# Expert 1's weight block sums move from GpSimd to VectorE's count stage, and expert 2's sums start later

## The edit

For expert 1, VectorE makes the four block sums, one behind each of the count blocks 4 to 7. ScalarE makes expert 1's high parts in three pieces behind the evictions of count blocks 35, 37 and 39. VectorE takes the low parts of T1 and T2 ahead of its last column sum. GpSimd no longer sums for expert 1, and its sums of expert 2 wait until all ten evictions of expert 0 are done (`acc_step`).

```diff
--- before.py
+++ after.py
@@ -438,8 +438,7 @@
                 w = stage[e % 2][:, :].rearrange("p (k f) -> p k f", k=KD)
                 b11, b12, b21, b22 = w[:, 0:2, 0:H], w[:, 0:2, H:D], w[:, 2:4, 0:H], w[:, 2:4, H:D]
                 pool.wait_ge(we_in[e % 2], 16 * (e // 2 + 1))
-                if e > 1:
-                    pool.wait_ge(wb_lo_done, BLOCKS * (e - 1))
+                pool.wait_ge(wb_lo_done, BLOCKS * (e - 1))
                 nc.gpsimd.tensor_tensor(t_sum[:, T1 - T1, :, :], b12, b11, ALU.subtract).then_inc(t_added, 1)
                 nc.gpsimd.tensor_tensor(t_sum[:, T3 - T1, :, :], b22, b12, ALU.subtract).then_inc(t_added, 1)
                 pool.wait_ge(t_added, 4 * (e - 1) + 1)
@@ -464,7 +463,6 @@
 
             pool.wait_ge(win_out, NW)
             nc.gpsimd.memset(split[:, 2 * KD * N:2 * KD * N + 4], 0.0).then_inc(s_pads, 1)
-            block_sums(1)
             pool.wait_ge(r_done, TILES)
             for total in s_sum:
                 nc.gpsimd.memset(total[:, :, :, R:128], 0.0).then_inc(s_pads, 1)
@@ -473,6 +471,7 @@
             pool.wait_ge(y_done, TILES)
             nc.gpsimd.memset(be_3[:, :], 0.0).then_inc(bias_zeroed, 1)
             nc.gpsimd.memset(w_t[:, :], 0.0).then_inc(bias_zeroed, 1)
+            pool.wait_ge(acc_step, TILES)
             for e in range(2, EXP):
                 block_sums(e)
 
@@ -562,30 +561,34 @@
                     block_out(LAST_SLOT[k])
             rectified(TILES - 1)
 
+            def high_blocks(e, n):
+
+                w = stage[e % 2][:, :].rearrange("p (k f) -> p k f", k=KD)
+                hi = wb_hi[e % 2]
+                if n == 0:
+                    act.wait_ge(we_in[e % 2], 16 * (e // 2 + 1))
+                    if e == 2:
+                        act.wait_ge(exp_done, TILES)
+                    if e > 2:
+                        act.wait_ge(product_done, PRODUCT["P4", PAIRS * (e - 2) - 1])
+                    nc.scalar.activation(hi[:, B11, :, :], w[:, 0:2, 0:H], ACT.Copy, scale=WSCALE).then_inc(wb_hi_done, 1)
+                if n == 1:
+                    nc.scalar.activation(hi[:, B21:B22 + 1, :, :].rearrange("p q k f -> p k q f"),
+                                         w[:, 2:4, :].rearrange("p k (q f) -> p k q f", q=2), ACT.Copy, scale=WSCALE).then_inc(wb_hi_done, 1)
+                if n == 2:
+                    act.wait_ge(t_added, 4 * e)
+                    nc.scalar.activation(hi[:, T1:T4 + 1, :, :], t_sum[:, :, :, :], ACT.Copy, scale=WSCALE).then_inc(wb_hi_done, 1)
+
             for w in range(max(LAST_SLOT.values()) + 1, NW):
                 block_out(w)
+                if w in (35, 37, 39):
+                    high_blocks(1, (w - 35) // 2)
                 if w == 30:
                     act.wait_ge(we_in[0], 16)
                     nc.scalar.activation(we_hi, stage[0][:, :], ACT.Copy, scale=WSCALE).then_inc(we_hi_done, 1)
                 if w == 32:
                     act.wait_ge(wg_in, 32)
                     nc.scalar.activation(wg_2[:, :, 0:G1], wg_sb[:, :, :], ACT.Copy, scale=WSCALE).then_inc(wg_hi_done, 1)
-            def high_blocks(e):
-
-                w = stage[e % 2][:, :].rearrange("p (k f) -> p k f", k=KD)
-                hi = wb_hi[e % 2]
-                act.wait_ge(we_in[e % 2], 16 * (e // 2 + 1))
-                if e == 2:
-                    act.wait_ge(exp_done, TILES)
-                if e > 2:
-                    act.wait_ge(product_done, PRODUCT["P4", PAIRS * (e - 2) - 1])
-                nc.scalar.activation(hi[:, B11, :, :], w[:, 0:2, 0:H], ACT.Copy, scale=WSCALE).then_inc(wb_hi_done, 1)
-                nc.scalar.activation(hi[:, B21:B22 + 1, :, :].rearrange("p q k f -> p k q f"),
-                                     w[:, 2:4, :].rearrange("p k (q f) -> p k q f", q=2), ACT.Copy, scale=WSCALE).then_inc(wb_hi_done, 1)
-                act.wait_ge(t_added, 4 * e)
-                nc.scalar.activation(hi[:, T1:T4 + 1, :, :], t_sum[:, :, :, :], ACT.Copy, scale=WSCALE).then_inc(wb_hi_done, 1)
-
-            high_blocks(1)
             act.wait_ge(g_done, TILES)
             for a, z in G_PARTS:
                 nc.scalar.activation(g_sb[:, :, a * R:z * R], g_view[:, :, a * R:z * R], ACT.Copy).then_inc(g_out, 1)
@@ -634,7 +637,8 @@
             act.wait_ge(w_hi_done, 1)
             nc.scalar.activation(w_3[:, :, 0:2 * EXP].rearrange("p t (r e) -> p t r e", r=2),
                                  w_hi[:, :, :].unsqueeze(2).broadcast_to([R, TILES, 2, EXP]), ACT.Copy).then_inc(w_3_ready, 1)
-            high_blocks(2)
+            for n in range(3):
+                high_blocks(2, n)
             act.wait_ge(be_in, 48)
             nc.scalar.activation(be_hi, be_in3, ACT.Copy).then_inc(be_hi_done, 1)
             act.wait_ge(bias_zeroed, 2)
@@ -642,7 +646,8 @@
                 act.wait_ge(w_turned, g + 1)
                 nc.scalar.activation(w_t[0:KB, a * R:z * R], ps_spare[0:KB, 0:(z - a) * R], ACT.Copy).then_inc(w_t_ready, 1)
             for e in range(3, EXP):
-                high_blocks(e)
+                for n in range(3):
+                    high_blocks(e, n)
 
             for u in range(UNITS - PAIRS, UNITS):
                 for name, i in (("P3", 2 * (u % PAIRS)), ("P4", 2 * (u % PAIRS) + 1)):
@@ -790,10 +795,29 @@
                     dve.wait_ge(a_summed, i - 1)
                 nc.vector.tensor_tensor(a_sum, a_t[0] if i == 1 else a_sum, a_t[i % 3], ALU.add).then_inc(a_summed, 1)
 
+            def block_sum(q):
+
+                w = stage[1][:, :].rearrange("p (k f) -> p k f", k=KD)
+                b11, b12, b21, b22 = w[:, 0:2, 0:H], w[:, 0:2, H:D], w[:, 2:4, 0:H], w[:, 2:4, H:D]
+                if q == T1:
+                    dve.wait_ge(we_in[1], 16)
+                    nc.vector.tensor_tensor(t_sum[:, T1 - T1, :, :], b12, b11, ALU.subtract).then_inc(t_added, 1)
+                if q == T3:
+                    nc.vector.tensor_tensor(t_sum[:, T3 - T1, :, :], b22, b12, ALU.subtract).then_inc(t_added, 1)
+                if q == T2:
+                    dve.wait_ge(t_added, 1)
+                    nc.vector.tensor_tensor(t_sum[:, T2 - T1, :, :], b22, t_sum[:, T1 - T1, :, :], ALU.subtract).then_inc(t_added, 1)
+                if q == T4:
+                    dve.wait_ge(t_added, 3)
+                    nc.vector.tensor_tensor(t_sum[:, T4 - T1, :, :], b21, t_sum[:, T2 - T1, :, :], ALU.subtract).then_inc(t_added, 1)
+
+            SUM_AT = {4: T1, 5: T3, 6: T2, 7: T4}
             for w in range(NW):
                 compare(w)
                 if w in NORM_AT:
                     first_norm(NORM_AT[w])
+                if w in SUM_AT:
+                    block_sum(SUM_AT[w])
                 if w >= 3 * WPT + 1 and (w - 1) % WPT == 0:
                     column_sum((w - 1) // WPT - 2)
             column_sum(TILES - 2)
@@ -814,10 +838,10 @@
                                                scalar=WSCALE, in1=wb_hi[e % 2][:, q, :, :],
                                                op0=ALU.mult, op1=ALU.subtract).then_inc(wb_lo_done, 1)
 
-            for q in (B11, B21, B22):
+            for q in (B11, B21, B22, T1, T2):
                 low_block(1, q)
             column_sum(TILES - 1)
-            for q in (T1, T2, T3, T4):
+            for q in (T3, T4):
                 low_block(1, q)
             nc.vector.tensor_reduce(be_mask[:, :], ident[0:KB, EXP:2 * EXP], AX_X, ALU.add).then_inc(mask_ready, 1)
             dve.wait_ge(deg_done, 1)
```

## The computation

```python
edge_index = jnp.stack([src, dst])
x = x + _L0_gnn_ref(_layernorm(x, axis=-1), edge_index, W1, b1, W2, b2)
# _L0_gnn_ref: h = relu(x @ W1 + b1) @ W2 + b2
#              return h + segment_sum(h[col], row, num_segments=h.shape[0])
x = x + _L0_ffn_ref(_layernorm(x, axis=-1)[None], W_gate, b_gate, W_thr, b_thr, W_exp, b_exp)[0]
# _L0_ffn_ref: weights[t, e] from a softmax gate less a threshold, normalised
#              ex_out = einsum('td,edf->etf', x, W_exp) + b_exp[:, None, :]
#              results = einsum('etf,te->tf', ex_out, weights)
```

## Where the time went without the edit

| what | value |
|---|---|
| median of three runs | 375.62 us (374.36 to 378.45) |
| profiled execution, its own time | 375.82 us |
| profiled span | 374.0 us |
| busy: TensorE, VectorE, ScalarE, GpSimd | 354.1, 320.9, 128.0, 61.9 us |
| stretch 76 to 131 us (count stage): TensorE, VectorE, ScalarE busy of 55.00 | 53.89, 53.60, 33.05 us |
| granted TensorE clock, 142 to 144, 146 to 150, 152 to 156 us | 1.00, 0.50, 1.00 |
| ScalarE conversion of a 128x2048 tile in the count stage (block 30), mean of one | 1.90 us |
| ScalarE eviction of a count block and the positions behind it | 0.38 and 0.71 us |

### Profiler output for the unedited kernel

One profiled execution on the slowest core, in us unless ns is written; L12 is line 12 of the kernel. 1 busy time (PEld: TensorE's weight loads), 2 busy tenths in 40 slices (PEclk: granted clock), 3 DMA queues, 4 the chain that ended last, 5 costly groups with the idle time before them and its releaser, 6 DMA issues.

```text
span 374.0 us, 7335 instructions
## 1 busy us (share of the span) xinstructions
PE 354.1 (95%) x2542; PEld 270.7 (72%) x2542; DVE 320.9 (86%) x561; ACT 128.0 (34%) x224; POOL 61.9 (17%) x87
## 2 busy tenths in 40 slices
PE   2899999999999988999979999999999999999995
PEld 2677787656656635466746888888888888888884
DVE  6699986999999999798789788888888888888764
ACT  5834354656576433377830312003021030110000
POOL 6000000000000070063680005040050410500000
PEclk9999999999999997999999999999999999999999
DMA  8970010222222250003000003030030300000133
GB/s 220 211 248 25 16 41 28 76 70 74 83 71 82 83 161 0 0 0 119 4 0 0 2 2 112 3 107 7 2 115 0 98 18 0 3 2 0 36 119 124
DMA packets 16273, 22.06 MB, mean 59 GB/s; under 512 B 2188, under 2 KB 9235, under 8 KB 16236
## 3 DMA queue, kind: packets, MB, share of 16 engines
q1 hardware_dynamic: 15820, 21.05, 19.1%
q10 hardware_dynamic: 416, 0.53, 0.6%
HBM read 12.77 MB, written 2.56 MB: 41 GB/s over the span
## 4 chain that ended last, share of the span: by engine, by line
PE 78%; DVE 11%; issue 4%; DMA 2%; DVEq 2%; ACT 1%; POOL 1%; ACTq 0%; POOLq 0%
PE ps_g L1196 10%; PE ps_g L1198 10%; PE ps_g L1197 10%; PE ps_g L1046 9%; PE ps_w L1084 8%; DVE split L766 4%; PE ps_g L1122 3%; PE ps_g L1032 3%; PE ps_a L1196 2%; DMA x_sb<-in_x_dram 2%; PE ps_a L1198 2%; PE ps_a L1197 2%; PE ps_w L1196 2%; PE ps_w L1198 2%; PE ps_w L1197 2%
## 5 line engine op out<-in xcount | busy, mean ns | idle before, releaser
L766 DVE TENSOR_TENSOR split<-places,keys 125x1536 f16<-125x1536 int16 (+2 forms) x125 | 91.1, 794 | 7.0 <-PE ps_w L1084 4.2
L920 DVE SCALAR_TENSOR_TENSOR x_sb<-ps_g,weight_s,x_sb 125x256 f32<-125x256 f32 (+1 forms) x142 | 75.1, 546 | 19.6 <-PE ps_g L1198 18.4
L1196 PE MATMUL ps_g<-wb_hi,places 128*128 128x256 f16 x212 | 57.8, 273 | 0.1
L1197 PE MATMUL ps_g<-wb_lo,places 128*128 128x256 f16 x212 | 57.8, 273 | 0.0
L1198 PE MATMUL ps_g<-wb_hi,r_sb 128*128 128x256 f16 x212 | 57.8, 273 | 0.0
L1084 PE MATMUL ps_w<-split 125*128 125x250 f16 x402 | 53.9, 270 | 2.3 <-DVE split L766 1.8
L1084 PEld LDWEIGHTS ps_w<-split 125*128 125x128 f16 x402 | 36.8, 97 | 20.8 <-DVE split L766 8.3
L1046 PE MATMUL ps_g<-late,r_sb 125*128 125x512 f32 (+3 forms) x120 | 50.5, 527 | 0.5 <-DMA late<-counts 0.5
L1196 PE MATMUL ps_g<-wb_hi,split 128*128 128x256 f16 x142 | 38.7, 273 | 0.0
L1197 PE MATMUL ps_g<-wb_lo,split 128*128 128x256 f16 x142 | 38.7, 273 | 0.0
L1198 PE MATMUL ps_g<-wb_hi,split 128*128 128x256 f16 x142 | 38.7, 273 | 0.0
(11 more groups left out here) (219 smaller groups left out, 679.7 us busy)
## 6 DMA issues: line engine op xcount, KB each, us to landing
stage<-in_L_ffn_W_exp_dram SPq DMA_DIRECT2D x8, 1024.0 KB, 5.7
late<-counts SPq DMA_DIRECT2D x50, 122.1 KB
x_sb<-in_x_dram SPq DMA_DIRECT2D x5, 448.0 KB, 11.4
out_dram<-x_sb SPq DMA_DIRECT2D x10, 224.0 KB
w_sb<-in_L_gnn_W_dram SPq DMA_DIRECT2D x2, 512.0 KB, 10.1
out_dram<-x_sb ACTq DMA_DIRECT2D x10, 26.0 KB
b_sb<-in_L_gnn_b_dram SPq DMA_DIRECT2D x1, 250.0 KB
x_sb<-in_x_dram ACTq DMA_DIRECT2D x1, 208.0 KB
```

Of the source, the lines that this page charges most:

```text
L766: nc.vector.tensor_tensor(hot[hot_at(w, p)][:, 0:n, :].rearrange("p c (k x j) -> p (c k) x j", k=SEGS, j=2), places[w % WPT][:, 0:n, :].re ...
L920: nc.vector.scalar_tensor_tensor(out=x_sb[:, i, a:z], in0=bank[0:R, at:at + z - a], scalar=weight_s[:, expert_of(u), i:i + 1], in1=x_sb[:, ...
L1196: nc.tensor.matmul(out_cols, hi_x, wb_hi[par][:, q, k, :], start=(opens and k == 0), stop=False, skip_group_check=True)
L1197: nc.tensor.matmul(out_cols, hi_x, wb_lo[par][:, q, k, :], start=False, stop=False, skip_group_check=True)
```

## A guess before measuring

TensorE, busy 95% of the span, sets the end; the change pays only where it waits for VectorE. 375.6 - 1.2 - 2.3 + 0.4 + 0.3 = 372.8 us, shaded to 372.5 for the clock, range 370.6 to 374.4.

## Measured

The edit saved 1.6% of the run time.

The changed kernel takes 369.84 us (median of four runs, 369.64 to 371.14), the kernel before 375.1 us beside it (four runs, 374.36 to 378.45); over 38 later executions the kernel before has a median of 375.86 us. The ratio is 0.9842, 95% interval 0.9802 to 0.9883. The profiled span is 368.2 us where it was 374.0.

A forecast was written before the change was run, and what follows sets the result against it.

The forecast's parts named there:

- both places: Where TensorE waits for VectorE beside GpSimd's sums: last column sum (1.2 us less) and gate chain (2.3 us less).
- The wait of 2.33 us at the gate goes: Gate chain: four small VectorE operations shrink by some 3 us, ending TensorE's wait for expert 0's first eviction: 2.3 us less.
- The end of the count stage gives the wait of 1.2 us at the column sum, and a clock that may no longer fall is a bonus of 0.3: Last column sum: TensorE's degree product no longer waits, 1.2 us less; possible 1 to 2 us clock gain shades 372.8 to 372.5.
- a start up to 0.6 us sooner: Last column sum: should start up to 0.6 us sooner with GpSimd silent, as low parts before it are no longer slowed.
- clock term: Granted clock 0.50 from 146 to 150 us: if it no longer falls, 1 to 2 us go; forecast shaded to 372.5.
- 0.4 us for ScalarE's conversions, 0.3 us for the overlap with expert 2's first low part, nothing for the sums: Added costs: conversions mostly between evictions, 0.4 us; expert 2's overlap, 0.3 us; four VectorE sums where it already waits, nothing.
- The count stage has no room, 378.1 us: Strongest slower case: VectorE and TensorE about 98% busy, so 2.4 us of sums and 3.6 us of conversions stretch count stage.

## Afterwards

### Why the prediction was right or wrong

The forecast was 372.5 us with a range of 370.6 to 374.4; the kernel takes 369.84 (ratio 0.9842, 0.9802 to 0.9883). The direction and both places were right, and the gain of 5.3 us is 2.2 us more than forecast. Faster by over 1%, which came about, had been given 0.36, and a time within 1% 0.60.

**The main cause.** GpSimd's block sums held up VectorE where VectorE held up TensorE. At the end of the count stage this is shown by taking it back: with four unused GpSimd subtractions of the same size added there, and VectorE's and ScalarE's new order kept, the kernel took 375.17 us and three low parts took 5.10 us in place of 1.89. The moves of expert 1 alone gave 370.47 us, from 375.88 beside it. At the gate it is shown by moving the sums away and nothing else: with the wait of GpSimd's expert 2 sums as the only change the kernel took 372.75 us. The Trainium skill, page "SBUF — State Buffer", section "Who interferes with whom", says that a VectorE instruction with two SBUF inputs contends with a GpSimd instruction that reads SBUF, and that issue order decides who blocks; the traces agree: VectorE's subtract-and-scale of two SBUF tiles took 1.7 us each beside GpSimd and 0.68 alone, while its evictions with one input in PSUM took 0.48 us with or without GpSimd.

**"The wait of 2.33 us at the gate goes": right.** The changed kernel has no such wait, and TensorE gained 2.4 us there in the profile.

**"The end of the count stage gives the wait of 1.2 us at the column sum, and a clock that may no longer fall is a bonus of 0.3": the step that failed.** The mechanism was right and the term too small. From the last run of graph products to the first transpose behind the second norm the changed kernel took 2.7 us less than the kernel before (22.48 for 25.16 us), and with the moves of expert 1 alone 3.3 us less (21.85). Two things are in this, in other shares in each execution.

- *An earlier start.* I took what the row of one execution showed as TensorE's wait. But GpSimd had also slowed the three low parts ahead of the column sum to 5.1 us, so VectorE was not free before 138.2 us, whenever the last transfer came. Now it is free at 135.95. A transfer that came at 138.1 us hid this in the changed kernel's profile, where the degree product gained 0.2 us on the work ahead of it; with the moves of expert 1 alone the transfer was in by 135.97 and the degree product gained 2.1. I had named a start up to 0.6 us sooner and put nothing in the sum for it.
- *The clock.* In the changed kernel's profile the stretch from the degree product to the first transpose took 13.02 us for 15.48, with the granted clock at 1.00 where it had been 0.50: 2.5 us. With the moves of expert 1 alone, where the clock fell for a shorter time, it took 14.31, which is 1.2 us less. And it is no matter of one profile: in 38 executions of the kernel before the mean clock was 0.981 to 0.995, 0.992 on average, never 1.000; in four of the changed kernel it was 1.000, 0.994, 0.994, 1.000. A mean of 0.992 over 374 us stands for some 6 us at half clock (0.008 x 374 x 2), at most 3 us lost; 0.997 for 2 us, at most 1.1. That is an estimate of 2 us at most, to be set against the 0.3 that the forecast took off.

How much of the missing 2.2 us each of the two is stays open. The clock alone does not fill it: the 22 executions of the kernel before with a mean clock of 0.994 or 0.995 took 375.5 us on average, the two of the changed kernel at 0.994 took 369.64 and 371.14, some 5 us less at the same clock, where the forecast without its clock term had 2.8.

What brings the clock down there is not settled. Delaying the column sum by 1.3 us on VectorE, GpSimd silent, took the kernel to 372.17 us and one profile back to 0.50, and in both profiled executions with ten unused products in TensorE's wait the clock stayed full behind it, which speaks for the wait. But in the changed kernel's profile TensorE had waited 1.68 us for the last transfer, until 138.10 us with the degree product at 139.90, and its clock did not fall. With the moves of expert 1 alone the clock fell to 0.82 in a window in which TensorE was busy throughout. And the unused products in the kernel before left the time at 375.85 us, with a mean clock of 0.994; in that profile the clock fell later, behind the gate wait. With both waits removed or filled the kernel took 372.2 us. So the lower share of half-clock time is measured, and that it comes from this one wait is not shown.

**"0.4 us for ScalarE's conversions, 0.3 us for the overlap with expert 2's first low part, nothing for the sums": close, a little too dear.** The four sums took 0.68 us each in time that VectorE had; the count stage lost 0.1 us in all. The low part took its usual 0.68 us, since VectorE was first and GpSimd was held up.

**"The count stage has no room, 378.1 us" did not come about.** The 98% busy of both engines is that of 76 to 131 us. The four sums stand ahead of it, from 48.7 to 58.2 us, where VectorE ran ahead of TensorE: it had waited 1.35 us before block 7 and 1.56 us before block 8, and with the sums it still waited 0.59 us. The conversions are inside that stretch, but on ScalarE, which was busy for 33.05 of the 55 us.

**What the forecast did not see: the parts don't add up.** The wait line alone gives 3.1 us and the moves of expert 1 alone 5.4, both together 5.3 to 6.0. With the moves alone the wait at the gate was already down from 2.33 to 0.83 us, since `te`, a VectorE operation of 0.17 us, was no longer caught behind two GpSimd memsets (1.77 us). Whether it is caught hangs on some 0.3 us: before, the first of GpSimd's sums for the fourth pair of token tiles began 0.3 us ahead of a VectorE subtraction (180.56 and 180.86 us) and went first; in the changed kernel VectorE was first by 0.05 us (177.59 and 177.64), and the two engines took turns in another order from there on. It is not a chance of one profile: `te` took 1.77 or 1.78 us in all five profiled kernels in which GpSimd subtracts at the end of the count stage, the one with four unused subtractions among them, and 0.17 us in all three in which it does not. By what way work that ended 40 us earlier shifts GpSimd's start is not known.

### What to carry to other kernels

Where VectorE is on the path, ask of each GpSimd operation beside it whether VectorE's operations read two SBUF tiles, and look at the operations ahead of the waited-for one too: the wait that one profile shows is only what the latest of several releasers left over. A half-clock stretch behind a wait can be part of the price; look at the mean clock of several executions, since a single profile shows one draw, and compare executions at the same mean clock before you put a gain down to it. Test parts of a change alone and together: two waits on one engine pair are not independent.

### What the runs showed of the hardware that I had not expected

- A VectorE operation on ten elements for each partition can take 1.77 us behind a GpSimd memset: in the kernel before `te` started at 188.39 us and ended at 190.16, the memset at 190.14. The same operation ahead of the memsets took 0.17 us. Several VectorE operations with one input in SBUF (0.22 us for the reciprocals) went through beside GpSimd's sums unslowed.
- TensorE's granted clock fell behind twenty one-column products with no idle time on the engine (4.00 of 4.00 us busy, 0.82 granted, in the run with the moves of expert 1 alone); what brought it down is not shown.
- The last count transfer, with 1 MB of weights issued about 1 us behind it, was in at 135.97 us or sooner in the run with the moves of expert 1 alone and at 138.1 us in the changed kernel, though their last count evictions started at 131.55 and 131.56 us. The column sum's start moves with it.
